# Dense pieces ahead of the edge counts, x in two parts, and the fourth norm's transposes and mean moved beside the router

### What does this kernel compute?

```python
x = x + sage_twice(_layernorm(x), edges)     # mean over neighbours @ Wl.T + bl + x @ Wr.T, relu
x = x + peer(_layernorm(x))
h = _layernorm(x)
x = x + relu((h + segment_sum(h[src], dst)) @ W1 + b1) @ W2 + b2      # GIN
h = _layernorm(x)                                                   # the fourth norm
logits = relu(h.mean(axis=0) @ r_w1 + r_b1) @ r_w2 + r_b2
sel = argmax(softmax(logits))
x = x + gqa(h, *params[sel], n_kv[sel])
```

### What does the change do?

The dense pieces run one ahead of the counts (`AHEAD = 1`) instead of two groups behind (`DENSE_AT = 2`). x comes in three transfers, tiles 0 to 1, 2 to 3 and 4 to 9; the second, and then the own weights `wB`, are issued ahead of the nine small bias transfers. The fourth norm writes each tile to its own part of `vals` instead of `row`; VectorE adds the tiles' rows up in `row`; the transposes stand behind the last inner GIN product, in two alternating PSUM banks, and the mean's columns come from small matmuls of `row` (tiles 0 to 8) and of tile 9 with a column of ones. ScalarE divides by the number of nodes.

```diff
--- before.py
+++ after.py
@@ -37,7 +37,7 @@
 KEY_W = TILES * KWIN
 TILE_MULT, TILE_SHIFT = 8389, 20
 ZERO_ACT, ZERO_DVE = 6, 3
-DENSE_AT = 2
+AHEAD = 1
 REM_WINDOW = 8
 REM_SET = 5
 REM_GROUP = 2 + REM_WINDOW * WINDOWS
@@ -131,7 +131,6 @@
         rz = sb("rz", [128, HEADS])
         b1c = sb("b1c", [128, FC])
         meanc = sb("meanc", [128, FC])
-        tile_sum = sb("tile_sum", [128, TILES, FC])
         rb1 = sb("rb1", [128, 1])
         rw2 = sb("rw2", [128, 3])
         hidr = sb("hidr", [128, 1])
@@ -239,6 +238,8 @@
         blend = (norm_x, row)
         psAdj = [ps[:, i, 0:SLOTS * WIN].rearrange("p (s w) -> p s w", w=WIN) for i in range(2)]
         psE = ps[:, 2, :]
+        psMean = ps[:, 0, 0:FC]
+        psX4 = [cols(1), cols(7)]
         psf = ps[0:ROWS, :, :].rearrange("p a b -> p (a b)")
 
         def psScore(i):
@@ -249,6 +250,7 @@
 
 
         x_first = sem("x_first")
+        x_second = sem("x_second")
         x_in = sem("x_in")
         ln1_act = sem("ln1_act")
         ln1_pool = sem("ln1_pool")
@@ -355,6 +357,7 @@
         x4_tr = sem("x4_tr")
         x4_trT = sem("x4_trT")
         x4_sum = sem("x4_sum")
+        x4_cols = sem("x4_cols")
         router_in = sem("router_in")
         r_mean = sem("r_mean")
         r_hid = sem("r_hid")
@@ -486,13 +489,14 @@
             x_tiles = a["x"].rearrange("(t p) n -> p t n", p=ROWS)
             sp.dma_start(regA[0:ROWS, 0:2, :], x_tiles[:, 0:2, :]).then_inc(x_first, 16)
             sp.dma_start(wA[:, :, :], w_view(a["Wl0T"])).then_inc(sage0_in, 16)
+            sp.dma_start(regA[0:ROWS, 2:4, :], x_tiles[:, 2:4, :]).then_inc(x_second, 16)
+            sp.dma_start(wB[:, :, :], w_view(a["Wr0T"])).then_inc(sage0_own_in, 16)
             sp.wait_ge(bias_cut_set, 4)
             sp.wait_ge(bias_zero, 1)
             for r in range(3):
                 for i in range(3):
                     sp.dma_start(biases[32 * r:32 * r + 1, i, :], bias_cut[:, r, i, :]).then_inc(bias_set, 16)
-            sp.dma_start(wB[:, :, :], w_view(a["Wr0T"])).then_inc(sage0_own_in, 16)
-            sp.dma_start(regA[0:ROWS, 2:TILES, :], x_tiles[:, 2:TILES, :]).then_inc(x_in, 16)
+            sp.dma_start(regA[0:ROWS, 4:TILES, :], x_tiles[:, 4:TILES, :]).then_inc(x_in, 16)
             for freed in FREED:
                 sp.sem_inc(freed, FREE)
             sp.dma_start(wC[:, :, :], w_view(a["Wl1T"])).then_inc(sage1_in, 16)
@@ -810,6 +814,8 @@
                 if t == 0:
                     act.wait_ge(x_first, 16)
                 elif t == 2:
+                    act.wait_ge(x_second, 16)
+                elif t == 4:
                     act.wait_ge(x_in, 16)
                 if t >= 1:
                     act.wait_ge(z_tr, t)
@@ -976,7 +982,7 @@
 
             def x4_T(t):
                 act.wait_ge(x4_tr, t + 1 + FREE)
-                nc.scalar.copy(x4T[:, :, ds(t * ROWS, ROWS)], psTr).then_inc(x4_trT, 1)
+                nc.scalar.copy(x4T[:, :, ds(t * ROWS, ROWS)], psX4[t % 2]).then_inc(x4_trT, 1)
 
             def gin_sum(t):
                 act.wait_ge(n_agg, t + 1)
@@ -999,9 +1005,10 @@
                 if t + 1 < TILES:
                     gin_sum(t + 1)
                 gin_relu(t)
-                if t >= 2:
-                    x4_T(t - 2)
-            x4_T(TILES - 2)
+            for t in range(TILES - 1):
+                x4_T(t)
+            act.wait_ge(x4_cols, 1)
+            nc.scalar.mul(meanc[:, :], psMean, 1.0 / NODES).then_inc(r_mean, 1)
             x4_T(TILES - 1)
 
 
@@ -1162,12 +1169,9 @@
                 add_window(n)
                 if n + 2 < GROUPS:
                     onehots(n + 2)
-                piece = n - 1 - DENSE_AT
-                if piece >= 0 and piece % 4 == 1:
+                piece = n - 1 + AHEAD
+                if piece % 4 == 1 and piece // 4 < TILES - 2:
                     neighbour_low(piece // 4)
-            in_loop = (GROUPS - DENSE_AT - 2) // 4 + (1 if (GROUPS - DENSE_AT - 2) % 4 >= 1 else 0)
-            for t in range(in_loop, TILES - 2):
-                neighbour_low(t)
 
 
             v.wait_ge(adj_added, GROUPS + FREE)
@@ -1411,30 +1415,26 @@
                 v.nop(nofuse=True)
                 nc.vector.bn_aggr(mv[0:ROWS, 0, :], st[0:ROWS, 0, :]).then_inc(x4_dve, 1)
                 v.wait_ge(x4_rstd, 2 * t + 2)
-                v.wait_ge(x4_tr, t + FREE)
-                nc.vector.tensor_scalar(row[0:ROWS, :].unsqueeze(1), xs[0:ROWS, ds(t, 1), :], mv[0:ROWS, 0, 0:1], rstd[0:ROWS, 0:1],
+                nc.vector.tensor_scalar(vals[:, ds(t, 1), :], xs[0:ROWS, ds(t, 1), :], mv[0:ROWS, 0, 0:1], rstd[0:ROWS, 0:1],
                                         ALU.subtract, ALU.mult).then_inc(x4_norm, 1)
 
-            def tile_sums(t):
-
-                v.wait_ge(x4_trT, t + 1 + FREE)
-                nc.vector.tensor_reduce(tile_sum[:, ds(t, 1), :].rearrange("p t c -> p (t c)"),
-                                        x4T[:, :, ds(t * ROWS, ROWS)], X, ALU.add).then_inc(x4_sum, 1)
+            def row_sums(t):
+
+                v.wait_ge(x4_norm, t + 1)
+                v.wait_ge(x4_sum, t)
+                v.nop(nofuse=True)
+                nc.vector.tensor_tensor(row[0:ROWS, :].unsqueeze(1), row[0:ROWS, :].unsqueeze(1), vals[:, ds(t, 1), :],
+                                        ALU.add).then_inc(x4_sum, 1)
 
             x3_tile(0)
+            v.wait_ge(x4_norm, 1)
+            nc.vector.tensor_copy(row[0:ROWS, :], vals[:, 0, :]).then_inc(x4_sum, 1)
             with v.Fori(1, TILES - 1) as t:
-                tile_sums(t - 1)
                 x3_tile(t)
+                row_sums(t)
             x3_tile(TILES - 1)
-            tile_sums(TILES - 2)
-            tile_sums(TILES - 1)
-
-
-            v.wait_ge(x4_sum, TILES)
-            nc.vector.tensor_reduce(meanc[:, :], tile_sum[:, :, :].rearrange("p t c -> p c t"), X, ALU.add
-                                    ).then_inc(r_mean, 1)
-            v.wait_ge(r_mean, 1)
-            nc.vector.tensor_scalar(meanc[:, :], meanc[:, :], 1.0 / NODES, None, ALU.mult).then_inc(r_mean, 1)
+
+
             v.wait_ge(r_logit, 1)
             v.wait_ge(b1_in, 64)
             nc.vector.tensor_tensor(rt[:, 0:3], psE[:, 4:7], rb2[:, :], ALU.add).then_inc(r_dve, 1)
@@ -1625,12 +1625,13 @@
                         pe.wait_ge(bias_set, 16 * 9)
                         bias(psR[t % 2], 0, True).then_inc(r_dense, 1)
 
+            for i in range(AHEAD):
+                dense_piece(i)
             for n in range(GROUPS):
                 pe.wait_ge(adj_onehot, n + 1)
                 count(n % 2).then_inc(adj_counted, 1)
-                if n >= DENSE_AT:
-                    dense_piece(n - DENSE_AT)
-            in_loop = GROUPS - DENSE_AT
+                dense_piece(n + AHEAD)
+            in_loop = GROUPS + AHEAD
             dense_piece(in_loop)
             pe.wait_ge(adj_added, GROUPS + FREE)
             spread = pe.value_load(flagi[0:1, 0:1], min_val=0, max_val=1)
@@ -1884,10 +1885,17 @@
 
             def x4_transposed(t):
                 pe.wait_ge(x4_norm, t + 1)
-                if t == 0:
-                    pe.wait_ge(n_aggT, SUM_BANKS.index(1) + 1 + FREE)
-                pe.wait_ge(x4_trT, t + FREE)
-                transpose4(psTr, row[0:ROWS, :]).then_inc(x4_tr, 1)
+                if t < 2:
+                    pe.wait_ge(n_aggT, TILES + FREE)
+                else:
+                    pe.wait_ge(x4_trT, t - 1 + FREE)
+                transpose4(psX4[t % 2], vals[:, t, :]).then_inc(x4_tr, 1)
+
+            def column_sums(x, start, stop):
+                for f in range(FC):
+                    last = mm(psMean[:, f:f + 1], x[:, 128 * f:128 * f + 128], ones_c[0:ROWS, 0:1],
+                              start=start and f == 0, stop=stop and f == FC - 1)
+                return last
 
             pe.wait_ge(ln3_done, TILES + FREE)
             pe.wait_ge(gin_in, 32)
@@ -1900,17 +1908,25 @@
             gin_outer(0)
             for t in range(2, TILES):
                 gin_inner(t)
-                x4_transposed(t - 2)
                 gin_outer(t - 1)
                 if 4 <= t < 4 + TILES - EARLY:
                     gin_whole(t + EARLY - 4)
+            for t in range(3):
+                x4_transposed(t)
             gin_outer(TILES - 1)
+            for t in range(3, TILES - 2):
+                x4_transposed(t)
+            pe.wait_ge(x4_sum, TILES - 1)
+            column_sums(row[0:ROWS, :], True, False)
             x4_transposed(TILES - 2)
+            pe.wait_ge(x4_norm, TILES)
+            column_sums(vals[:, TILES - 1, :], False, True).then_inc(x4_cols, 1)
             x4_transposed(TILES - 1)
 
 
             pe.wait_ge(router_in, 16)
-            pe.wait_ge(r_mean, 2)
+            pe.wait_ge(r_mean, 1)
+            pe.wait_ge(x3_done, TILES + FREE)
             pe.wait_ge(b1_in, 64)
             for f in range(FC):
                 last = mm(psE[:, 0:1], rw1[:, f, :], meanc[:, f:f + 1], start=f == 0, stop=f == FC - 1)
```

### What did one profiled run look like?

One profiled execution on the slowest core, in us unless ns is written; L12 is line 12 of the kernel. 1 busy time (PEld: TensorE's weight loads), 2 busy tenths in 40 slices (PEclk: granted clock), 3 DMA queues, 4 the chain that ended last, 5 costly groups with the idle time before them and its releaser, 6 DMA issues.

```text
span 1062.5 us, 21685 instructions
## 1 busy us (share of the span) xinstructions
PE 983.2 (93%) x7404; PEld 706.4 (66%) x7404; DVE 667.8 (63%) x1956; ACT 451.7 (43%) x1033; POOL 203.7 (19%) x347
## 2 busy tenths in 40 slices
PE   2999998989999999888999599998999999999997
PEld 2555566656677667678787355547787777877775
DVE  8799553399999999970222444307666666656553
ACT  4444511134555555552212233316555544654552
POOL 2111000144666666662000000000000000000000
PEclk9999999999999999998999899999999999999999
DMA  5600100000000000400000053100000000000000
GB/s 142 160 1 2 39 22 1 11 11 12 11 10 10 10 10 10 152 4 2 1 2 1 2 150 79 35 0 1 11 0 10 10 10 3 6 10 10 10 0 20
DMA packets 23399, 26.29 MB, mean 25 GB/s; under 512 B 7746, under 2 KB 14146, under 8 KB 23340
## 3 DMA queue, kind: packets, MB, share of 16 engines
q1 hardware_dynamic: 23340, 25.48, 8.7%
HBM read 19.06 MB, written 2.56 MB: 20 GB/s over the span
## 4 chain that ended last, share of the span: by engine, by line
PE 60%; DVE 24%; issue 6%; ACT 4%; DMA 3%; POOL 1%; DVEq 1%; SPq 1%; ACTq 0%; POOLq 0%
PE ps L1718 11%; PE ps L2011 7%; PE ps L1928 6%; PE ps L1996 6%; DVE i L1336 5%; PE ps L1725 4%; PE ps L1738 4%; PE ps L1971 4%; DVE work L1366 4%; DVE v L1334 4%; PE ps L1623 3%; PE ps L1972 3%; DVE z L1364 3%; PE ps L1612 3%; DVE nmax L1505 3%
## 5 line engine op out<-in xcount | busy, mean ns | idle before, releaser
L1045 ACT ACTIVATE adj<-ps,nmax 125x226 f32<-125x226 f32 (+3 forms) x160 | 123.5, 777 | 143.1 <-DVE nmax L1505 74.0
L1505 DVE TENSOR_REDUCE nmax<-ps 125x1 f32<-125x1250 f32 x80 | 115.7, 1446 | 35.2 <-PE ps L1972 34.3
L1996 PEld LDWEIGHTS ps<-ident,adj 125*125 125x125 f32 x800 | 118.3, 187 | 17.3 <-DVE wC L1521 0.5
L1996 PE MATMUL ps<-ident,adj 125*125 125x125 f32 x800 | 128.1, 274 | 0.7 <-DVE wC L1521 0.3
L1718 PE MATMUL ps<-wD,colB 128*125 128x512 f32 x200 | 91.2, 598 | 6.1 <-ACT regB L1060 4.4
L769 POOL COPY adj<-rinv 125x512 f32<-125x512 f32 x10 | 6.1, 613 | 443.3 <-DVE rinv L1543 443.3
L1971 PE MATMUL ps<-adj,regA 128*125 128x512 f16 (+2 forms) x240 | 85.9, 358 | 3.0 <-ACT adj L1045 2.9
L1972 PE MATMUL ps<-adj,regA 128*125 128x512 f16 (+2 forms) x240 | 81.1, 338 | 0.0
L1718 PEld LDWEIGHTS ps<-wD,colB 128*125 128x125 f32 x200 | 36.1, 187 | 49.3 <-issue 43.2
L1336 DVE FIND_INDEX8 i<-v,work 125x8 uint32<-125x256 f32 x160 | 64.0, 420 | 0.0
L1334 DVE MAX8 v<-work 125x8 f32<-125x256 f32 x160 | 55.3, 412 | 10.6 <-ACT work L887 10.6
(11 more groups left out here) (256 smaller groups left out, 2089.5 us busy)
## 6 DMA issues: line engine op xcount, KB each, us to landing
xres<-in_x SPq DMA_DIRECT2D x10, 250.0 KB
out_x<-adj SPq DMA_DIRECT2D x10, 250.0 KB
regA<-in_x SPq DMA_DIRECT2D x1, 2000.0 KB
adj<-adj SPq DMA_DIRECT2D x8, 208.5 KB, 4.1
wA<-in_Wl0T SPq DMA_DIRECT2D x1, 1024.0 KB, 12.7
wB<-in_Wr0T SPq DMA_DIRECT2D x1, 1024.0 KB, 5.5
wC<-in_Wl1T SPq DMA_DIRECT2D x1, 1024.0 KB, 22.4
wD<-in_Wr1T SPq DMA_DIRECT2D x1, 1024.0 KB, 18.7
```

The lines of the kernel that those rows point to most:

```text
L1045: nc.scalar.activation(probs[h % 2][:, lo:hi], psScore(h % 2)[:, lo:hi], ACT.Exp, bias=nmax[0:ROWS, h:h + 1], accum_out=psum_p[0:ROWS, i, ...
L1505: nc.vector.tensor_reduce(nmax[0:ROWS, h:h + 1], psScore(h % 2), X, ALU.max, negate=True).then_inc(a_max, 1)
L1996: last = tr(psTP[bank][:, ROWS * (k - lo):ROWS * (k - lo + 1)], probs[h % 2][:, ROWS * k:ROWS * (k + 1)], idr)
```

### What were the times without the change?

| | before |
|---|---|
| median of 3 runs | 1065.87 us (1064.33 to 1066.55) |
| the profiled execution's time | 1064.7 us |
| its span | 1062.5 us |
| mean granted TensorE clock | 0.987 of full speed |
| TensorE busy | 983.2 us, 93% of the span |
| VectorE busy | 667.8 us, 63% |
| ScalarE busy | 451.7 us, 43% |
| GpSimd busy | 203.7 us, 19% |

### What happened to the run time?

Faster: a run takes 1.3% less time than it did.

| | before | after |
|---|---|---|
| median, same job | 1065.10 us (1064.32 to 1066.55, 4 runs) | 1052.27 us (1049.18 to 1053.05, 4 runs) |
| ratio after to before | | 0.9873, 95% interval 0.9849 to 0.9896 |
| the profiled execution's time | 1064.7 us | 1049.18 us |
| its span, granted clock | 1062.5 us, 0.987 | 1047.4 us, 0.991 |

In a second job the same kernel took 1050.05 us against 1065.77, 15.7 us faster. The profiled execution was the fastest of its job, so the two traces differ by more than the medians do: 15.1 us.

A forecast was written before the change was run, and what follows sets the result against it. The prediction took TensorE to bound both places, so filled idle time counts. Net gains of 4 us in the first stage and 2.5 us at the router gave 1065.9 - 6.5 = 1059.4 us, range 1055.5 to 1064.0.

The forecast's parts named there:

- 4 in the first stage: First stage: net estimate of 4 us earlier, from filled idle time and fewer dense pieces behind the last count.
- 2.5 at the router: Router: net estimate of 2.5 us earlier, from transposes filling idle time, against two new sets of small matmuls.
- the price of about 3 us: First stage: early first piece delays VectorE's first count, and casts limit the tail; net put at 4 us.
- its two gains there: First stage: the third tile's 1.94 us gap goes, and 5.4 us of dense pieces leave the tail.
- The wait of 1.94 us before the third tile: First stage: TensorE's idle time before the third tile's transposes should go, since two tiles of x come earlier.
- Three pieces fewer, 5.4 us: End of first stage: dense pieces, 1.81 us each, move ahead by three, so 5.4 us fewer follow the last count.
- The first piece, ahead of the first count: Start of first stage: 3.75 us at low clock; VectorE's count about 6 us later, counts' end unchanged within 1 us.
- The casts on ScalarE: Tail of first stage: casts of the counts, with the last tile's halves, become the limit.
- the slow patch: First stage: the slow patch of 5.32 us was to move only, not go.
- 5.9 us of idle time: Router: eight transposes, at most 0.65 us each, leave the full loop and fill idle time of 0.99, 3.03 and 1.88 us.
- at most 3.7 us of small matmuls: Router: two new sets of eight small matmuls at 1.83 us a set, less if the clock stays up.

### Why was the prediction wrong: two places read rightly, a price that did not come, and two gains sized too small?

The forecast was 6.5 us: 4 in the first stage and 2.5 at the router. The measured gain was 12.8 us in one comparison and 15.7 us in a second. Direction and both places were right; the sizes were not. With the first-stage half alone the kernel took 1054.3 us against 1065.88, 11.6 us faster; with the fourth norm's half alone 1060.6 us, 5.3 us faster. The main cause of the gain is the first stage: x for the third and fourth tile arrives in time, and the dense pieces, now ahead of the counts, fill the time in which TensorE used to wait. From 13 us to the first product with the counts TensorE's idle time fell from 10.5 to 5.7 us, and its busy time, at a higher clock, from 108.4 to 105.6 us. That is 7.7 of the 15.1 us between the two traces. Of the others, 5.4 us are the router's, 1.4 us stand in the 60 us behind the first product with the counts (131.95 to 191.70 us before; granted clock 0.97 before, 1.00 after) and 1.1 us between 429 and 515 us; 0.6 us are lost behind the router.

The step that failed most plainly is the price of about 3 us that the forecast took off in the first stage, for the early first piece and for the casts behind the counts: its two gains there were 1.9 and 5.4 us, 7.3 in sum, and it allowed 4. In sum no such price shows in the runs. The steps one by one:

1. The wait of 1.94 us before the third tile should go. It went, but the new order of the transfers alone gave 6.1 us (1059.78 us). By attention's first product the trace of that run is 5.3 us ahead: 2.1 us at the wait, 0.4 us in front of it and 1.7 us in the tail, both from a higher clock (tile 9's product took 3.63 us instead of 5.32), and 1.1 us between 429 and 515 us, in a stretch that the change doesn't touch. So the wait was sized about right; the forecast gave the granted clock nothing in the first stage.
2. Three pieces fewer, 5.4 us, should stand behind the last count, and part of that should be lost again. Put on top of the new transfers the pieces moved the kernel from 1059.78 to 1054.3 us, 5.5 us, and the first product with the counts from 127.67 to 122.18 us. So the 5.4 us came in full. What the forecast did not say is that they need the transfers. With the pieces ahead and the transfers of before it took 1067.33 us, 1.5 us slower than before, since TensorE then waited 9.60 us for the third tile and its clock fell to 0.62 and 0.74 of full speed.
3. The first piece, ahead of the first count, should be the price: VectorE gets that count about 6 us later and the counts end where they did, within 1 us. VectorE got its first count 4.0 us later (24.98 against 20.98 us), yet the last count ended 1.4 us earlier (109.79 us). The piece cost TensorE little, because it stands where TensorE had been idle: before, three counts waited 7.8 us in all for VectorE's one-hot rows, and after, no such wait is left; a wait of 3.7 us for the first tile's norm and the 1.2 us in the tail stand instead. Nor were its 3.75 us at the low clock new to VectorE: before, they stood between counts 2 and 3 and held VectorE back there for 3.7 us.
4. The casts on ScalarE should become the limit of the tail, and the slow patch should only move. The first half held: the chain now runs through the casts to 124.24 us, and TensorE waits 1.2 us. The second failed: the granted clock in the tail was 0.93 before and 1.00 after. In all four traces with the new transfers (the change twice, its first stage alone, the transfers alone) no low stretch stands in the tail; in all four with the old ones (before, the fourth norm's half, the mean alone, the pieces ahead alone) the granted clock falls to 0.57 to 0.73 in one window of 4 us between 122 and 134 us. That it follows from the transfers is likely by this count; no run isolated it.
5. At the router, 5.9 us of idle time should be filled and at most 3.7 us of small matmuls are new. Of the idle time 5.0 us went (10.95 to 5.98 us). The price was taken from eight matmuls that stood behind an idle TensorE, 1.83 us; behind the transposes the clock was up and a set took 0.79 us, which makes 2.1 us less for two sets. The router's own eight fell too, from 1.85 to 0.86 us in the chain of waits. These two terms are 3.1 us, about what the forecast's 2.5 us lack to the 5.4 us of the traces (4.57 in the loop, 0.87 behind it) and the 5.3 us timed.

Which part of this half does it was also tried: with the mean by rows but the transposes left in the loop the kernel took 1065.26 us against 1065.77, a ratio of 0.9987 (0.9973 to 1.0). By subtraction the transposes' place is worth the rest.

That luck with the granted clock made up all beyond the forecast is ruled out. At a clock of 0.984 the kernel before took 1064.04 to 1066.25 us and the full change 1051.83 to 1053.05 us.

The Trainium skill, in "TensorE: Matmul & The Clock Gate", Part 1, says that the array's clock is granted at half or at full rate by how busy the array has been. The traces agree: four dense 128x512 matmuls take 3.75 us at the start and 1.96 us later, and the router's eight small matmuls took 1.72 us in one execution of the full change and 1.01 us in another. In "Perfetto Trace Analysis", DMA Optimizations, the Trainium skill says that splitting transfers "may allow some to start sooner". The run with x split and its second part moved forward, 6.1 us faster, agrees, though it changed size and order at once.

Left open: how much of the new transfers' gain is the split of x and how much its new order, since they were only tried together. The stretch between 429 and 515 us was 84.5 to 85.7 us long in five traces and 87.1 to 87.4 us in three, the change once among each; its granted clock was 0.96 in the first and 0.92 to 0.94 in the others, and what decides it was not tried. Of the 2.9 us between the two comparisons of the full change (12.8 and 15.7 us) 2.2 us are the full change's own medians, which go with their granted clocks, and 0.7 us are those of the kernel before; what makes the clock differ between executions of one kernel was not tried.

### What carries over to other kernels?

Price a small instruction at the clock that its new neighbours will leave it, not at the clock of the idle place it was read from: the router's eight matmuls took 1.85 us behind a wait and 0.86 us behind work. Work moved into its engine's own idle time is no price at all: the piece put ahead of the first count took the place of waits of 7.8 us. Before moving work forward, look at what the work behind it will then wait for: the same three pieces were worth 5.5 us with the data there and gave nothing (1.5 us slower at the median) without. Work that only feeds a later stage (here the transposes) belongs out of a loop in which its engine is full and into the wait that follows.

### What did the runs show of the hardware?

A wait of TensorE can cost more than its own length, but need not. In the run with the pieces ahead and the old transfers, 9.60 us of waiting were followed by a stretch at a granted clock of 0.74, in which a piece of 1.81 us took 3.22 us. With the mean by rows alone, the wait before the third tile was 3.42 us and the piece behind it took 3.40 us, at a granted clock of 0.66 from 47 to 52 us; in the kernel before that wait was 1.94 us and the piece took 1.81 us, at 1.00. Later in the same run with the mean by rows, a wait of 2.18 us before the last norm was followed by 1.71 us for the router's eight matmuls, which took 1.01 us in the full change without that wait.

The clock can also fall while TensorE is busy all the time. In the kernel before TensorE was busy through all of 122 to 126 us, behind twenty 1x1 matmuls of 2.27 us in all, and the granted clock was 0.73. The same twenty matmuls were followed by no such fall in the four traces with the new transfers.

At the start the profile's clock column says less than the durations. From 13 to 27 us of the kernel after it reads 1.00, while four dense matmuls took 3.75 us there and 1.96 us behind them.

Executions of one and the same kernel differed by 3.6 us (1048.23 and 1051.83 us) with granted clocks of 0.991 and 0.984.
